# The last weight transfer issued one block later and the padding cleared by ScalarE, in the two mixtures of a hybrid attention and mixture-of-experts kernel

## What was changed

The wait for the cleared half and the issue of `w2b` move from SyncE's program in the normalization block to the head of SyncE's program in the main block. The clearing moves from GpSimd, where it followed the power, to the head of ScalarE's program in the normalization block; it is written as a copy, scaled by zero, of a column of the identity that is repeated over all 4096 elements of a partition.

```diff
@@ -753,11 +753,10 @@
             es = slice(4 * c, 4 * c + 4)
             sp.dma_start(w13_sb[:, es, :, :], w13[:, es]).then_inc(w_in, 16)
         sp.dma_start(w2_sb[:, :, 0, :], w2a).then_inc(w_in, 16)
-        sp.wait_ge(w2_zero, 1)
-        sp.dma_start(w2_sb[0:R2, :, 1, :], w2b).then_inc(w_in, 16)
-
-    def zero_rows(pool):
-        nc.gpsimd.memset(w2_sb[:, :, 1, :], 0.0).then_inc(w2_zero, 1)
+
+    def zero_rows(act):
+        blank = m.ident[:, 0:1].unsqueeze(2).broadcast_to([P, EXPERTS, E])
+        nc.scalar.activation(w2_sb[:, :, 1, :], blank, ACT.Copy, scale=0.0).then_inc(w2_zero, 1)
 
     def gate_pair(u):
 
@@ -769,7 +768,7 @@
 
     with ExitStack() as inner:
         layer_norm(nc, inner, f"{tag}_ln", m, xn=xn, split_f32=True, per_pair=gate_pair,
-                   more={"sync": load_weights, "pool": zero_rows})
+                   more={"sync": load_weights, "scalar_first": zero_rows})
 
     G = [P, NT, EXPERTS]
     shifted, prob, rest = sb("shifted", G), sb("prob", G), sb("rest", G)
@@ -849,6 +848,8 @@
                 src = m.xs[tag][ds(b, 1)].rearrange("a p c -> (a p) c")
                 sp.dma_start(xg[c][:, :], src).then_inc(xg_in[c], 16)
 
+            sp.wait_ge(w2_zero, 1)
+            sp.dma_start(w2_sb[0:R2, :, 1, :], w2b).then_inc(w_in, 16)
             sp.wait_ge(scattered, 16 * 2 * NT)
             for b in range(4):
                 load(b, b)
```

## The computation

```python
x = x + attn_a(layernorm(x))      # 1024 tokens, width 256, 16 heads of 128
x = x + ffn(layernorm(x))         # first mixture
x = x + attn_b(layernorm(x))      # causal, rotary, 16 heads of 16
x = x + ffn(layernorm(x))         # second mixture, the same weights

def ffn(t):                       # 16 experts, inner width 176, two experts for each token
    scores = softmax(t @ gate_w.T)
    weights, indices = top_k(scores, 2)
    for e in range(16):
        w_e = sum(where(indices == e, weights, 0.0), axis=-1)
        y = y + ((silu(t @ w1[e].T) * (t @ w3[e].T)) @ w2[e].T) * w_e[:, None]
    return y + shared_swiglu(t)   # shared expert, inner width 352
```

## Where the time went without the edit

| | value |
|---|---|
| time, median of 3 runs | 1219.17 us (1216.72 to 1220.47) |
| the profiled execution | 1209.56 us, span 1207.8 us |
| TensorE busy | 1074.0 us, 89% of the span |
| VectorE busy | 846.2 us, 70% |
| ScalarE busy | 627.4 us, 52% |
| GpSimd busy | 359.1 us, 30% |
| mean granted TensorE clock | 0.938 |

### One profiled run, no edit

The page is one execution under the profiler, slowest core; times in us unless marked ns, Lnnn a source line. Parts: engine busy times, 40 slices in busy tenths (PEclk is TensorE's granted clock), DMA queues, the critical chain, the costliest instruction groups (busy, mean ns, idle before and its releaser), DMA issues. The chain is left out here.

```text
span 1207.8 us, 22897 instructions
## 1 busy us (share of the span) xinstructions
PE 1074.0 (89%) x7488; PEld 887.0 (73%) x7488; DVE 846.2 (70%) x1878; ACT 627.4 (52%) x1152; POOL 359.1 (30%) x361
## 2 busy tenths in 40 slices
PE   4899999999999999999999957899376889767995
PEld 4799999999999999999999957555363333366553
DVE  5578777877877787787787764676647575365675
ACT  3566656655655665666566523365112567622661
POOL 4333313312432331342233222633101122325231
PEclk9899999999999999999999986899776899968998
DMA  7900000000000000000000018232235300064234
GB/s 211 188 19 14 4 11 14 13 0 13 13 0 13 13 13 0 13 13 0 0 0 1 1 58 286 85 96 75 77 83 95 54 2 2 2 266 109 76 92 131
DMA packets 38740, 65.18 MB, mean 54 GB/s; under 512 B 6358, under 2 KB 29750, under 8 KB 37526
## 3 DMA queue, kind: packets, MB, share of 16 engines
q1 hardware_dynamic: 34326, 53.36, 16.6%
q0 software_dynamic: 3840, 10.51, 2.5%
q10 hardware_dynamic: 512, 0.53, 0.2%
HBM read 39.95 MB, written 17.87 MB: 48 GB/s over the span
## 5 line engine op out<-in xcount | busy, mean ns | idle before, releaser
L448 ACT ACTIVATE a_pt_hi<-a_t_ps 128x512 fp32r<-128x512 f32 x256 | 139.3, 596 | 108.0 <-PE a_t_ps L649 107.6
L525 DVE TENSOR_REDUCE a_neg_max<-a_s_ps 128x1 f32<-128x1024 f32 x128 | 156.1, 1219 | 37.4 <-PE a_s_ps L175 37.1
L533 DVE TENSOR_TENSOR a_pt_lo<-a_t_ps,a_pt_hi 128x512 fp32r<-128x512 f32 x256 | 164.1, 682 | 8.0 <-ACT a_pt_hi L448 1.0
L173 PE MATMUL a_pv_ps<-a_pt_hi,a_v_hi 128*128 128x256 f32 x512 | 154.6, 302 | 1.0 <-DVE a_ot_lo L539 1.0
L502 DVE CUSTOM_DVE_ANT_0 a_junk<-a_qkv 128x128 f32<-128x128 f32 x256 | 99.0, 387 | 78.7 <-ACT a_qkv L412 72.5
L339 POOL TENSOR_TENSOR a_rrms<-a_msq,a_minus_half 128x8 f32<-128x8 f32 x32 | 52.5, 1640 | 333.4 <-DVE a_msq L509 333.4
L436 ACT ACTIVATE a_probs<-a_s_ps,a_neg_max 128x1024 f32<-128x1024 f32 x128 | 143.6, 1122 | 4.1 <-DVE a_neg_max L525 4.1
L175 PE MATMUL a_pv_ps<-a_pt_hi,a_v_lo 128*128 128x256 f32 x512 | 144.3, 282 | 0.0
L174 PE MATMUL a_pv_ps<-a_pt_lo,a_v_hi 128*128 128x256 f32 x512 | 144.1, 281 | 0.0
L412 ACT ACTIVATE a_qkv<-a_mm_ps 128x384 f32<-128x384 f32 x124 | 61.0, 492 | 154.8 <-PE a_mm_ps L175 154.8
L649 PE MATMUL a_t_ps<-m_ident,a_probs 128*128 128x128 f32 x1024 | 133.0, 272 | 0.1
(11 more groups left out here) (257 smaller groups left out, 2393.6 us busy)
## 6 DMA issues: line engine op xcount, KB each, us to landing
moe_w_sb<-in_w SPq DMA_DIRECT2D x8, 1408.0 KB, 11.6
sorted_rows_moe<-a_blank SPq DMA_DIRECT2D x8, 771.0 KB
moe_xg<-sorted_rows_moe SPq DMA_DIRECT2D x48, 128.5 KB, 2.1
a_w_raw<-in_w_qkv SPq DMA_DIRECT2D x16, 384.0 KB, 3.0
moe_w_sb<-in_w2a SPq DMA_DIRECT2D x2, 2048.0 KB, 23.6
moe_rows<-results SPq DMA_DIRECT2D x16, 256.0 KB, 4.9
a_wo_raw<-in_w_o SPq DMA_DIRECT2D x1, 2048.0 KB
moe_w_sb<-in_w2b SPq DMA_DIRECT2D x2, 768.0 KB, 24.1
```

The source lines that it names most:

```text
L173: nc.tensor.matmul(out, w_hi, x_hi, start=start, stop=False, **kw)
L448: nc.scalar.activation(pt_hi[J % 2][:, 4 * a:4 * a + 4, (t % 2) * P:(t % 2 + 1) * P], t_ps[a][:, :, :], ACT.Copy).then_inc(p_hi_out, 1)
L525: nc.vector.tensor_reduce(neg_max[:, q:q + 1], s_ps[q][:, :], AX.X, ALU.max, negate=True).then_inc(s_max, 1)
L533: nc.vector.tensor_tensor(pt_lo[t // 2 % 2][where], t_ps[a][:, :, :], f32(pt_hi[t // 2 % 2][where]), ALU.subtract).then_inc(p_lo_out, 1)
```

## On the chip

Run time went down by 0.95%.

| | before | after |
|---|---|---|
| time, median | 1219.17 us | 1205.26 us (1203.94 to 1212.20, 5 runs) |
| ratio to before | | 0.9905, 95% interval 0.9880 to 0.9929 |
| the profiled execution | 1209.56 us, span 1207.8 us | 1212.20 us, span 1210.5 us |
| mean granted TensorE clock of it | 0.938 | 0.924 |

A forecast was written before the change was run, and what follows sets the result against it. The prediction took each normalization block as a chain to a barrier, lengthened by GpSimd's clearing and, in the first, SyncE's issue. Savings of 6.4 + 3.6 = 10.0 us, less 0.5 us, gave 1209.7 us, between 1203.5 and 1215.5.

The forecast's parts named there:

- The clearing on GpSimd holds VectorE: Normalization blocks: the first VectorE operation beside GpSimd's clearing takes 3.57 us instead of 0.40; 3.2 us saved in each mixture.
- ScalarE clears for nothing: Normalization blocks: clearing 4096 elements takes ScalarE about 3.8 us, less than its idle time before its first transposes; costs nothing.
- SyncE's issue of the last transfer holds the first barrier: First mixture's normalization block: SyncE's 14.54 us issue delays the main block behind TensorE; moving it saves 3.6 us there only.
- The sum as separate savings: Both normalization blocks: 6.4 us from the clearing plus 3.6 us from the issue, added to 10.0 us.
- 0.5 us off for sorting against the weights' traffic: Main blocks: the sorting's indirect transfers, moved earlier, meet the rest of the weights' traffic; 0.5 us taken off the saving.
- the 1223.5 us given for it: Both main blocks: engines wait for weights, from a late last piece or slow sorting, losing 7 us each; slower overall 0.03.

## Review

### Why the prediction was right in its main mechanism and low in its size

The forecast was 9.5 us less, 0.8%: 10.0 us from the two normalization blocks, less 0.5 us for sorting against the weights' traffic, from 1219.17 to 1209.7 us. The measured ratio stands for 0.95%, 11.6 us, which is 2.1 us more than forecast; the median of 1205.26 us lies 4.4 us below 1209.7. The main cause is that the barrier at the end of each mixture's normalization block falls earlier: the blocks went from 21.38 to 14.60 us and from 17.91 to 14.75 us, 9.94 us together. In three traces of the changed kernel they measured 14.60 to 14.61 us and 14.74 to 14.75 us.

**The clearing on GpSimd holds VectorE, 3.2 us in each mixture: right.** The 3.52 us clearing started 0.10 us ahead of the first normalizing operation, which then took 3.57 us instead of about 0.40 and ended 0.15 us behind the clearing. With the clearing on ScalarE all sixteen normalizing operations took 0.40 to 0.42 us, with the same weight transfers beside them; with the clearing left on GpSimd and only the issue moved the long one was back, 3.57 us. So it is the clearing and not the transfers. The Trainium skill, "SBUF — State Buffer", section "Who interferes with whom", says that VectorE's second pair of SBUF ports is GpSimd's only pair, and that whichever is issued first, a GpSimd operation or a VectorE `tensor_scalar` in a two-port mode, holds it to its end, while ScalarE never waits. The traces agree as far as they go: the VectorE operation ended just behind the clearing, and ScalarE's own clearing took 3.62 us beside normalizing operations of the usual length in all four traces that have it there. That this `tensor_scalar` runs in a two-port mode is not shown.

**ScalarE clears for nothing: right.** The prediction put 3.8 us on it by estimate and gave no row for ScalarE's idle time. In the trace of before ScalarE did nothing in the block until its first work, 7.8 us after the start:

```profile
725.31 0.60 ACT L165 ACTIVATE m_xnt<-moe_ln_xps 128x512 f32<-128x512 f32 x1 [15.72 <-PE moe_ln_xps L147]
```

With the change its clearing took 3.62 us, from 717.96 to 721.58, and its next work came at 722.60. The margin is 1.0 us; a clearing longer by more than that would have been on the path.

**SyncE's issue of the last transfer holds the first barrier for 3.6 us: right.** The issue is the time for which SyncE is held while it hands a transfer over. With the issue alone moved into the main block the first block fell from 21.38 to 17.75 us and the second stayed at 17.90 us.

**The sum as separate savings: right for the whole change, wrong part by part.** The prediction put 6.4 us down to the clearing and 3.6 us to the issue, and saw the issue at work in the first mixture only. The clearing moved alone saved nothing: blocks of 22.23 and 17.76 us, ratio 1.0000 (0.9980 to 1.0021). TensorE was done 3.2 us earlier, but the issue then ended the blocks, in both mixtures. The issue alone saved 3.6 us in the blocks, both together 9.9 us. The barrier waits for the later of two ends. The table gives the issue in the first mixture, in us from the start of its normalization block:

| | issue starts | issue takes | issue ends | TensorE ends | block ends |
|---|---|---|---|---|---|
| before | 6.16 | 14.54 | 20.70 | 17.45 | 21.38 |
| clearing on ScalarE alone | 6.69 | 14.87 | 21.56 | 14.29 | 22.23 |
| issue moved alone | 17.73 | 2.67 | 20.40 | 17.45 | 17.75 |
| both | 14.58 | 7.10 | 21.68 | 14.29 | 14.60 |

Whenever it starts, the issue ends 20.4 to 21.7 us after the start of the block (21.9 us in a further trace of the whole change). An earlier start only makes it longer. From this I read that it is held by the transfers issued ahead of it; no run took those transfers away. The second mixture's block begins without the four transfers for the attention that the first one issues ahead of the weights. The issue there before:

```profile
1072.12 10.64 SPq L757 DMA_DIRECT2D moe_w_sb<-in_w2b  x1
```

It ended 17.0 us after the start of that block, and 17.1 us with the clearing alone moved, though it then began 2.7 us earlier in the block. TensorE ended at 17.60 us before and at 14.4 with the clearing on ScalarE. So in the second mixture moving the issue saves only once the clearing no longer delays TensorE, and moving the clearing saves only once the issue is out of the block.

**0.5 us off for sorting against the weights' traffic: not seen.** This term of the sum measured nothing. The first main block took 126.01 us before and 125.71, 126.00 and 126.00 us after. The first indirect transfer took 1.21 us on GpSimd both before and after, the next ones 0.96 us. The way in which it could have been slower, weights that land after the sorted rows, did not come about either (the 1223.5 us given for it should be 1223.7: 1209.7 and twice 7 us). No weight transfer landed later than 24.8 us after its issue began, so the last piece of the first mixture, issued at 732.52, was there by 757.3, and the expert blocks were released by the sorted rows at 763.26.

**The rest, 1.7 us of 11.6 beyond the blocks: it goes with TensorE's clock, by estimate, and whether by chance is not settled.** The prediction has no term for the second attention. That stretch took 200.9 and 213.2 us in two traces of the kernel before, and 213.3, 204.0 and 207.9 us in three with the change, with the same instructions; the mean granted clock in it goes from 0.86 to 0.77 as it gets longer. Of the clock's two levels, 2.4 GHz (1.00) and 1.2 GHz (0.50), it spends more time at the lower. Three comparisons of the whole change gave 11.6, 14.1 and 9.4 us; the 9.94 us of the blocks lies inside the intervals of the first and the third and at the edge of the second (0.9850 to 0.9918, where 9.94 us is 0.9918).

The clock of each execution says more. Among 18 executions of the kernel before, the time falls by about 6 us for each 0.01 of mean granted clock. In the comparisons that gave 14.1 and 9.4 us the executions with the change had 0.0088 and 0.0047 more clock than those without. Some 0.0035 of this comes from the blocks themselves, as 9.9 us less at a granted clock near 0.50 raise the mean. With the clock outside the blocks held equal, the same fit leaves about 11 and 8.5 us for the change, each give or take 1.7 us, and about 4.8 us, give or take 1.3, for the issue moved alone, whose blocks account for 3.6 us. These are estimates, and 9.9 and 3.6 us agree with them. They do not say why the clock was higher: in the comparison that gave 14.1 us all four executions with the change lay at 0.935 or above, and the 18 of the kernel before beside them at 0.935 or below. No run takes the blocks' timing apart from the clock, so an effect of the change on it stays open.

### What to carry to other kernels

At a barrier, write down when each engine arrives: a saving on one is worth only its distance to the next, so two changes that save nothing and 3.6 us apart can save 9.9 us together, as here. SyncE, issuing a transfer behind 7.7 MB of others, was itself held for 14.5 us; put such an issue where that engine has nothing else to do, not ahead of a barrier. Where the first of a row of equal VectorE operations is nine times as long as the rest (3.57 us against 0.40), look for a GpSimd operation that started just ahead of it, and give that work to an idle ScalarE.

### What the runs showed of the hardware that was not expected

- Issuing a transfer costs SyncE less the later it is begun behind the same others: the same 768 KB transfer took 14.87, 14.54, 7.10 and 2.67 us to issue when begun 6.7, 6.2, 14.6 and 17.7 us after the start of the first block. In the second mixture it took 13.43, 10.64, 1.55 and 0.64 us begun at 3.7, 6.3, 14.7 and 17.9 us. Its end stayed within 20.4 to 21.7 us and, until it was begun at 17.9 us, within 16.3 to 17.1 us.
- One kernel's second attention takes 200.9 or 213.2 us, a difference larger than the whole gain of 9.9 us, with the granted clock of that stretch at 0.86 or 0.77. One profiled execution of each kernel pointed the wrong way (1207.8 against 1210.5 us of span); the lengths of the stretches that the change touches repeated to 0.02 us.
